# Layer 2 experts: gathers and scatters issued in turn by GpSimd, with each scatter one group later

### Which function is being tuned?

```python
E, K, CAP, H, I = 64, 6, 64, 256, 96
scores = softmax(xf @ gate_w.T)
topk_w, topk_idx = top_k(scores, K)
...
gx = xp[buf_tok]                                   # E x CAP rows of x, gathered
gu = einsum('ech,ehi->eci', gx, gate_up_proj)
g, u = split(gu, 2, axis=-1)
hid = silu(g) * u
eo = einsum('eci,eih->ech', hid, down_proj) * buf_w[..., None]
routed = zeros((T + 1, h)).at[buf_tok.reshape(-1)].add(eo.reshape(-1, h))[:T]
shared = silu(xf @ shared_gate_w.T) * (xf @ shared_up_w.T) @ shared_down_w.T
return routed + shared
```

### Which lines change?

GpSimd's loop issues one gather of group g + 2 and one scatter of group g - 1 in turn, four of each. Before, it issued four gathers of group g + 2 and then four scatters of group g. In the first iteration there are only gathers; the last three groups' scatters stand alone. Nothing else is altered.

```diff
-            def put(g):
+            def put(g, pairs=range(PAIRS)):
                 b = g % 2
                 pool.wait_ge(put_ready, count_of(g))
-                for q in range(PAIRS):
+                for q in pairs:
                     pool.wait_ge(eo_ready, 2 * g + q // 2 + 1)
                     pool.indirect_dma_start(
                         results[:, :], bass.IndirectOffsetOnAxis(put_at[:, g, q:q + 1], 0), eo[b][:, q, :], None,
...
             for g in range(GROUPS):
-                if g + 2 < GROUPS:
-                    take(g + 2)
-                put(g)
+                if g + 2 >= GROUPS:
+                    put(g - 1)
+                    continue
+                for q in range(PAIRS):
+                    take(g + 2, range(q, q + 1))
+                    if g >= 1:
+                        put(g - 1, range(q, q + 1))
+            put(GROUPS - 1)
```

### What does the profiler show before the change?

How to read it: one execution, slowest core, us unless ns; L and a number is a source line. 1 busy time by engine, 2 the same in 40 slices (tenths; PEclk the granted TensorE clock), 3 DMA queues, 4 the chain that set the end, 5 groups by cost and what they waited for, 6 DMA issues and landing times. The chain is left out here.

```text
span 2319.2 us, 52385 instructions
## 1 busy us (share of the span) xinstructions
PE 1939.5 (84%) x21291; PEld 1337.0 (58%) x21293; DVE 1214.6 (52%) x3220; ACT 836.5 (36%) x1973; POOL 459.6 (20%) x536
## 2 busy tenths in 40 slices
PE   7994779997999996676899999999999797779568
PEld 3542654565677664454666676666666674546445
DVE  6657542434465335734566566666666227552541
ACT  1012321221453222232666657666665202220120
POOL 0002320232000322551221122122121003710200
PEclk9997989997999997786999999999999798799679
DMA  4000000341500425752001001000100217730000
GB/s 160 0 0 14 1 5 1 121 180 47 218 1 4 128 83 167 242 195 82 30 21 40 21 21 40 21 21 24 37 21 21 65 33 238 239 134 2 9 7 19
DMA packets 55235, 157.39 MB, mean 68 GB/s; under 512 B 12803, under 2 KB 29785, under 8 KB 50726
## 3 DMA queue, kind: packets, MB, share of 16 engines
q1 hardware_dynamic: 45110, 128.84, 16.7%
q0 software_dynamic: 9888, 25.20, 3.3%
HBM read 115.36 MB, written 40.48 MB: 67 GB/s over the span
## 5 line engine op out<-in xcount | busy, mean ns | idle before, releaser
L2247 PE MATMUL l_heads_ps_p<-xnT,l2a_w 128*128 128x512 f32 x512 | 253.5, 620 | 8.6 <-DMA l2a_w<-in_l_w_heads 8.6
L2647 DVE SCALAR_TENSOR_TENSOR l_heads_taps<-l_heads_padded,l_heads_conv,l_heads_taps 128x1024 f32<-128x1024 f32 x144 | 183.7, 1286 | 8.2 <-ACT l_heads_taps L2473 7.5
L2247 PEld LDWEIGHTS l_heads_ps_p<-xnT,l2a_w 128*128 128x128 f32 x512 | 88.4, 191 | 79.9 <-issue 63.2
L206 PE MATMUL norm_turn<-zeros,ident 128*128 128x512 f32 x120 | 66.1, 707 | 53.9 <-PEq L60 53.9
L2822 POOL TENSOR_TENSOR l_heads_e<-l2a_table,l_heads_row 128x512 f32<-128x512 f32 x32 | 33.3, 1042 | 389.9 <-DVE l_heads_first L2658 384.5
L197 ACT ACT_TABLE_LOAD x10 | 12.8, 1283 | 217.9 <-PEq L60 217.9
L379 PE MATMUL l_ffn_a_ps_w<-l_ffn_a_term,ident 128*128 128x512 f32 x240 | 76.7, 473 | 8.9 <-DVE l_ffn_a_term L477 8.9
L578 POOL TENSOR_TENSOR l_qkv_by_sin<-l_qkv_raw,l_qkv_angle 128x512 f32<-128x512 f32 (+1 forms) x16 | 23.2, 1451 | 284.0 <-ACT l_qkv_raw L566 280.6
L206 PEld LDWEIGHTS norm_turn<-zeros,ident 128*128 128x128 f32 x120 | 26.1, 226 | 88.2 <-issue 88.2
L2473 ACT ACTIVATE l_heads_taps<-l_heads_ps_p,l_heads_conv 128x512 f32<-128x512 f32 x96 | 76.0, 792 | 0.0
L2472 ACT COPY l_heads_padded<-l_heads_ps_p 128x512 f32<-128x512 f32 x96 | 56.5, 589 | 52.5 <-PE l_heads_ps_p L2247 52.5
(11 more groups left out here) (697 smaller groups left out, 4924.6 us busy)
## 6 DMA issues: line engine op xcount, KB each, us to landing
l_results<-zeros SPq DMA_DIRECT2D x24, 512.0 KB, 6.2
l_ffn_a_w_in<-in_l_in_w SPq DMA_DIRECT2D x8, 1536.0 KB, 10.7
l_ffn_b_w_in<-in_l_in_w SPq DMA_DIRECT2D x8, 1536.0 KB, 9.5
l2a_w<-in_l_w_heads SPq DMA_DIRECT2D x16, 512.0 KB, 3.7
l_heads_row<-l_rows SPq DMA_DIRECT2D x16, 512.0 KB, 4.8
l_ffn_a_w_out<-in_l_out_w SPq DMA_DIRECT2D x8, 768.0 KB, 8.5
l_ffn_a_w_in<-l_results SPq DMA_DIRECT2D x8, 768.0 KB, 6.5
l_ffn_b_w_out<-in_l_out_w SPq DMA_DIRECT2D x8, 768.0 KB, 8.4
```

The source lines that it names most:

```text
L206: pe.matmul(turn[:, i % KC, (i // KC) % HALVES, :], core.ident[:], core.zeros[:, 0:HALF], start=True, stop=True)
L2247: mm = pe.matmul(ps_p[half][:], w[b][:, which, c, :], core.xnT[:, c, half * HALF:(half + 1) * HALF], start=(c == 0), stop=(c == KC - 1))
L2647: dve.scalar_tensor_tensor(out=taps[which][:], in0=padded[which][:, :, j:j + SEQ], scalar=conv[p % 2][:, which, j:j + 1], in1=taps[which][ ...
```

### How fast was the old version?

| | before |
|---|---|
| median of three runs | 2323.51 us |
| profiled execution's own time | 2320.97 us |
| its span | 2319.2 us |
| TensorE matmul busy | 1939.5 us (84%) |
| VectorE busy | 1214.6 us (52%) |
| GpSimd busy | 459.6 us (20%) |
| mean granted TensorE clock | 0.905 |

### What was predicted before the run?

The prediction took a ring through GpSimd to bound layer 2's expert stages: 9.4 + 8.5 + 7 = 24.9 us per two groups, making group 7 5.6 us later. Both stages: 11 us, so 2335 us, 8 in 10 between 2320 and 2347.

### Faster or slower?

Run time went up by 0.54%.

The changed kernel took 2331.87 us (median of 20 runs, 2325.96 to 2341.5), the kernel before 2320.85 us in the same comparison; the ratio is 1.0054, 95% interval [1.0042, 1.0066]. The ratio goes by the means, which lie 12.5 us apart (the medians 11.0 us), and leaves out one run of the kernel before in a slower state, 3301.92 us.

The account below looks back on a forecast made before the run.

Parts of the forecast that it names:

- one ring: Layer 2's expert stages: a ring through GpSimd, not TensorE, sets the pace; two groups cost 9.4 + 8.5 + 7 = 24.9 us.
- The change removes no issue and only a small wait, the one for the products `eo`: GpSimd, expert stage: issue stays 11.3 us a group; waits for eo are only 7.4 us in the whole stage.
- The last gather starts 8.5 us after the indices: GpSimd block starting with its indices: last gather issued after three gathers and three scatters, 8.5 us; the scatters take 4.1 us.
- GpSimd stands empty before group 3's indices: Start of the stage: group 3's block can't start before its indices at 958.1, while group 0's scatters wait behind it.
- 9.4 us from a turning to the indices of the group two ahead: From the turning of group 2's tokens at 962.64 to group 4's indices written at 972.05: 9.4 us.
- 7 us from the last gather to landing: From a group's last gather to landing: estimated 7 us, below the 8.6 seen, since the gathers are spread out.
- Group 7 is turned 5.6 us later in each stage and all that follows is shifted by as much: Group 7 turned at 1023.4 instead of 1017.79, 5.6 us later; all that follows waits; second stage alike, 11 us in all.
- The other side, a gain through landings of 4 us: Landings about 4 us, GpSimd without waits at 10.5 us a group: 5 us a stage gained, 2313 us; faster by over 0.3%: 0.08.

### Why was the prediction right, and where its terms were off?

The forecast was 2335 us, 11 us slower, by a sum over one ring: turning of a group, indices of the group two ahead, its gathers, their landing, its turning. The main cause is the one named there, and it is shown by runs: with scatters in turn with the gathers, a group's fourth gather is issued 8.8 us after its first instead of 3.8 to 5.2 us, and its rows can only be turned when the fourth has landed. By this the last group is turned 3.9 and 3.0 us later in the two expert stages, and TensorE does the work behind it at a lower granted clock, which brings the loss to 5.2 and 6.7 us. With the scatters left a group behind but issued after the four gathers, the time fell from 1.0054 of that of the kernel before to 1.0011 [0.9994, 1.0028]. With only one gather held back behind four scatters it was 1.0061 [1.0026, 1.0096], the full loss without any alternation. With the scatter first in each pair, 8.8 us kept, it was 1.0059 [1.0038, 1.008]; with two scatters and two gathers in turn, the gathers 7.5 us apart, 1.0023 [1.0001, 1.0045], which is not clear of the changed kernel.

- *The change removes no issue and only a small wait, the one for the products `eo`.* Right, though the wait was not removed whole. In the first stage issuing took 71.3 us before and 70.9 after. The waits for `eo` fell by 5.8 us in the first stage and by 5.2 in the second (9.0 to 3.8), and those for the indices rose by 9.2 and 13.1 us (second stage: 16.9 to 30.0).
- *The last gather starts 8.5 us after the indices.* Right in kind, too small in size. In the first stage it was 9.7 us from the writing of `take_at` for groups 3, 4 and 6: 0.9 us to the first gather, 8.8 us to the last. For groups 5 and 7 it was 11.2 and 11.8 us, since GpSimd was still issuing the block before when their indices came.
- *GpSimd stands empty before group 3's indices.* Seen, 4.83 us, but not what made the kernel slower. The order with four gathers first waited there 5.07 us and measured 1.0011; a scatter put into the wait brought nothing back.
- *9.4 us from a turning to the indices of the group two ahead.* Right: 9.7 us for group 4's indices, 9.1 and 10.2 us for those of groups 5 and 6.
- *7 us from the last gather to landing.* Too large. In groups 3 to 7 TensorE turned the rows 5.5, 6.9, 5.7, 2.8 and 2.9 us after the last gather's issue in the first stage, 5.0 us on average over both stages. The gathers that are spread out landed sooner.
- *Group 7 is turned 5.6 us later in each stage and all that follows is shifted by as much.* The first half was too large: 3.9 and 3.0 us, as the landings, on average 2.0 us shorter than assumed, outweighed the longer way from the indices to the last gather. The second half missed a term. From the turning of group 7 to the scatter of its results the kernel before ran TensorE at its upper level (granted clock 1.00, 10.03 and 10.04 us), the changed one at 0.86 and 0.71, for 11.56 and 14.02 us. TensorE had just waited 2.08 and 4.80 us for gathers, where it did not wait before. That adds 1.5 and 4.0 us. In the other four orders of issue the same went together: after waits of 2.24, 5.55 and 6.76 us the granted clock of this stretch was 0.75, 0.82 and 0.86, and 1.00 where TensorE had waited 1.09 us, 0.86 us or not at all. The size of the drop does not follow the length of the wait, and no run changed the wait alone. So the 11 us of the forecast stand against 11.9 us in the two stretches, but 6.9 us of these come from the term that it had and the rest from one that it did not have: the closeness of the number is in good part luck.
- *The other side, a gain through landings of 4 us.* Landings did fall to 5.0 us and partly to 2.8, and it did not help: each turn of the ring, which takes in two groups, still held a spread of 8.8 us and a wait of GpSimd for indices (2.84 and 3.91 us before groups 4 and 6 in the first stage), so GpSimd did not run without waits, as that side required.

### What carries over to other kernels?

When a consumer needs all parts of a batch, its time is set by the last part to be issued; put the batch's issues side by side and let work that nobody waits for follow, even if the issuing engine idles at the head. Work that is put off must still be done: with the gathers first and the scatters a group late, group 7 came 2.4 and 3.1 us earlier, and a backlog of 16 scatters behind its gathers (12 in the kernel before) ate it. A delay on TensorE can cost twice, once as the wait and once as a lower clock in the work behind it: look at the granted clock of the stretch that follows.

### What did the runs show of the hardware?

- An indirect DMA cost GpSimd 0.94 to 1.03 us of issue for most, and 1.3 to 1.6 us for some. Most of the long ones overlap VectorE's writing of the one-hot tiles in bf16, but the overlap does not suffice. In the changed kernel that writing took 4.96 us from 955.17: the issue at 958.33 is long (1.46 us), those at 955.75 and 957.00 are short (0.95 and 1.02), and the one at 960.09 is long (1.53) as the writing ends. With the four gathers first, all four of group 3 took 0.95 to 0.96 us beside the same writing. The Trainium skill, "DMA: Bandwidth & Descriptors", section "SWDGE vs HWDGE vs iDMA", says that GpSimd writes the descriptors of its DMAs to rings in SBUF and that VectorE can lock it out of that memory in a two-port mode. The long issues could come from that, but the short ones show that the same writing need not slow an issue, and no run here shows in which mode VectorE ran.
- The issue is not the transfer. The gather at 964.53 kept GpSimd for 0.98 us, and TensorE could use the rows at 970.02. The Trainium skill, "Perfetto Trace Analysis", section "DMA Instruction — SWDGE (GPSIMD)", says that the profiler ends such a DMA when its descriptors are made and not when the data have moved; this trace agrees.
- Landing changed with the order of issue. From the last gather's issue to the turning of groups 4 and 6, for which TensorE waited in both stages of the kernel before (8.6, 5.5, 9.1 and 6.6 us), it was 7.4 us on average there, and 7.3 us with the four gathers first; in the changed kernel it was 5.1 us (6.9, 2.8, 5.0 and 5.5), and 4.8 us where the fourth gather was issued alone behind four scatters. The medians of the trace for a single gather go the same way in the first stage (8.2 before, 5.1 after) but not in the second (2.8 and 5.5), so they are not relied on here. Which part of it is the queue of gathers and which the weights loaded at the same time was not tried.
